# Token pooling of the gates in four column groups of TensorE, and the first expert's weights requested before the other choices are read

### Which function is being tuned?

```python
def _L1_ffn_ref(x, attn_w, attn_b, gate_w, gate_b, w1, b1, w2, b2):
    scores = x @ attn_w + attn_b                 # (2, 2304, 1)
    aw = jax.nn.softmax(scores, axis=1)          # over the 2304 tokens of a sample
    pooled = jnp.sum(x * aw, axis=1)             # (2, 256)
    gates = jax.nn.softmax(pooled @ gate_w + gate_b, axis=-1)
    _, idx = jax.lax.top_k(gates, K)             # 2 of 8 experts for each sample
    ...
    h = gelu(x @ w1[e] + b1[e]); eo = gelu(h @ w2[e] + b2[e])   # of the chosen experts
    return weighted sum of eo over the chosen experts
```

### Which lines change?

In `gates`, tile t of the tokens adds to the output row at partition 32 x (t mod 4), so that each sample has four partial rows, in four groups of 32 columns of TensorE. `pooled` is now 128 partitions high and cleared by GpSimd. The sum of the exponentials is spread to all partitions by a product with a 128x128 tile of ones ahead of the pooling, and VectorE takes its reciprocal then. VectorE scales the partial rows 0 and 32, ScalarE those at 64 and 96. The product that turns the row into columns now runs over 128 partitions and so adds the four partial rows as well. In `experts`, SyncE reads the first expert's number, requests its weights, and reads the other three numbers after that.

```diff
-        inv = sb("inv", [1, B])
-        pooled = sb("pooled", [1, B, D])
+        inv = sb("inv", [P, B])
+        NQ = P // DH
+        pooled = sb("pooled", [P, B, D])
...
             def _(pool):
                 nc.gpsimd.memset(ones[:, :], 1.0).then_inc(ones_ready, 1)
+                pool.wait_ge(ones_ready, 1)
+                nc.gpsimd.memset(pooled[:, :, :], 0.0).then_inc(pooled_clear, 1)
...
+                dve.wait_ge(inv_spread, 1)
+                nc.vector.reciprocal(inv[:, :], banks[:, 4, 0:B]).then_inc(inv_ready, 1)
+                dve.wait_ge(inv_ready, 1)
+                dve.wait_ge(pooled_clear, 1)
                 dve.wait_ge(pooled_done, 1)
-                link(nc.vector.reciprocal(inv[:, :], banks[0:1, 4, 0:B]))
-                for b in range(B):
-                    last = nc.vector.tensor_scalar(pooled[:, b, :], banks[0:1, 2 + b, 0:D], inv[:, b:b + 1], None, ALU.mult)
+                for q in range(NQ // 2):
+                    row = slice(q * DH, q * DH + 1)
+                    for b in range(B):
+                        last = nc.vector.tensor_scalar(pooled[row, b, :], banks[row, 2 + b, 0:D], inv[row, b:b + 1], None, ALU.mult)
                 last.then_inc(pooled_ready, 1)
...
                 last.then_inc(exp_done, 1)
+                act.wait_ge(inv_ready, 1)
+                act.wait_ge(pooled_clear, 1)
+                act.wait_ge(pooled_done, 1)
+                for q in range(NQ // 2, NQ):
+                    row = slice(q * DH, q * DH + 1)
+                    for b in range(B):
+                        last = nc.scalar.mul(pooled[row, b, :], banks[row, 2 + b, 0:D], inv[row, b:b + 1])
+                last.then_inc(pooled_act, 1)
...
                 pe.wait_ge(exp_done, 1)
+                nc.tensor.matmul(banks[:, 4, 0:B], ones[:, :], esum[:, :], start=True, stop=True).then_inc(inv_spread, 1)
                 for b in range(B):
-                    nc.tensor.matmul(banks[0:1, 4, b:b + 1], esum[:, b:b + 1], ones[:, 0:1], start=True, stop=True)
                     for t in range(TB):
-                        last = nc.tensor.matmul(banks[0:1, 2 + b, 0:D], e[:, b * TB + t:b * TB + t + 1], k.y[:, b * TB + t, :],
-                                                start=(t == 0), stop=(t == TB - 1))
+                        q = t % NQ
+                        last = nc.tensor.matmul(banks[q * DH:q * DH + 1, 2 + b, 0:D], e[:, b * TB + t:b * TB + t + 1], k.y[:, b * TB + t, :],
+                                                start=(t < NQ), stop=(t >= TB - NQ))
                 last.then_inc(pooled_done, 1)
                 pe.wait_ge(pooled_ready, 1)
+                pe.wait_ge(pooled_act, 1)
                 for b in range(B):
                     for j in range(CH):
-                        last = nc.tensor.matmul(banks[:, 5, b * CH + j:b * CH + j + 1], pooled[:, b, j * P:(j + 1) * P], ones[0:1, 0:1],
+                        last = nc.tensor.matmul(banks[:, 5, b * CH + j:b * CH + j + 1], pooled[:, b, j * P:(j + 1) * P], ones[:, 0:1],
                                                 start=True, stop=True)
...
-                chosen = [sp.value_load(k.chosen[0:1, n // TOPK, n % TOPK:n % TOPK + 1], min_val=0, max_val=NE - 1) for n in range(NX)]
+                def choice(n):
+                    return sp.value_load(k.chosen[0:1, n // TOPK, n % TOPK:n % TOPK + 1], min_val=0, max_val=NE - 1)
+
+                chosen = [choice(0)]
                 load(0, chosen[0])
+                chosen += [choice(n) for n in range(1, NX)]
```

More of the change, by code:

```diff
@@ L1875, in gates @@
         w_landed, ones_ready, dve_step = sem("w_landed"), sem("ones_ready"), sem("dve_step")
+        pooled_clear, inv_spread, inv_ready, pooled_act = sem("pooled_clear"), sem("inv_spread"), sem("inv_ready"), sem("pooled_act")
         part_ready, part_t, top_ready, top_cast, neg_ready = (
```

### What did one profiled run look like?

The page is one execution under the profiler, slowest core; times in us unless marked ns, Lnnn a source line. Parts: engine busy times, 40 slices in busy tenths (PEclk is TensorE's granted clock), DMA queues, the critical chain, the costliest instruction groups (busy, mean ns, idle before and its releaser), DMA issues. The chain is left out here.

```text
span 1501.1 us, 31689 instructions
## 1 busy us (share of the span) xinstructions
PE 1352.8 (90%) x10316; PEld 1209.7 (81%) x10316; DVE 993.4 (66%) x2272; ACT 725.9 (48%) x1952; POOL 367.9 (25%) x522
## 2 busy tenths in 40 slices
PE   3987999999799769989999899997599999999998
PEld 2986767777589659976668799994499999999998
DVE  4554988889689664457741688884356656666654
ACT  4454877778556325546531566661233333333332
POOL 2100222222121165003200455551122213122110
PEclk7897999999879979989999999998799999999999
DMA  6998778787211046024700000000400100200000
GB/s 214 281 341 273 242 238 266 229 265 251 71 53 53 1 162 193 10 68 117 162 1 0 5 0 2 1 0 1 113 1 0 57 22 21 78 1 0 12 22 31
DMA packets 100546, 144.84 MB, mean 96 GB/s; under 512 B 15194, under 2 KB 86170, under 8 KB 98914
## 3 DMA queue, kind: packets, MB, share of 16 engines
q1 hardware_dynamic: 88546, 105.64, 21.9%
q0 software_dynamic: 11904, 37.97, 9.1%
HBM read 97.71 MB, written 44.48 MB: 95 GB/s over the span
## 5 line engine op out<-in xcount | busy, mean ns | idle before, releaser
L2165 ACT ACTIVATE moe_hid<-banks,moe_b 128x384 f32<-128x384 f32 x192 | 111.7, 582 | 268.1 <-PE banks L121 268.0
L2206 DVE CAST moe_hid_hi<-moe_hid 128x384 fp32r<-128x384 f32 x192 | 106.4, 554 | 150.1 <-ACT moe_hid L2165 148.5
L778 ACT ACTIVATE na_probs<-banks,na_neg_max 96x252 f32<-96x252 f32 x384 | 174.5, 461 | 52.4 <-DVE na_neg_max L715 42.0
L715 DVE TENSOR_REDUCE na_neg_max<-banks 96x2 f32<-96x504 f32 x192 | 125.3, 670 | 28.4 <-PE banks L642 28.3
L119 PE MATMUL banks<-moe_y_hi,moe_w_hi 128*128 128x384 f32 x384 | 132.0, 344 | 12.2 <-DVE moe_w_lo L2230 12.1
L2208 DVE TENSOR_TENSOR moe_hid_lo<-moe_hid,moe_hid_hi 128x384 fp32r<-128x384 f32 x192 | 129.4, 674 | 6.7
L119 PE MATMUL banks<-moe_hid_hi,moe_w_hi 128*128 128x384 f32 x384 | 130.2, 339 | 0.0
L120 PE MATMUL banks<-moe_y_lo,moe_w_hi 128*128 128x384 f32 x384 | 129.9, 338 | 0.0
L121 PE MATMUL banks<-moe_y_hi,moe_w_lo 128*128 128x384 f32 x384 | 129.9, 338 | 0.0
L121 PE MATMUL banks<-moe_hid_hi,moe_w_lo 128*128 128x384 f32 x384 | 129.2, 336 | 0.0
L120 PE MATMUL banks<-moe_hid_lo,moe_w_hi 128*128 128x384 f32 x384 | 129.1, 336 | 0.0
(11 more groups left out here) (298 smaller groups left out, 3378.3 us busy)
## 6 DMA issues: line engine op xcount, KB each, us to landing
na_k<-k_parts SPq DMA_DIRECT2D x24, 672.0 KB, 8.1
k_w<-k_parts POOLq DMA_DIRECT2D x48, 288.0 KB, 6.9
na_v_w<-v_pad SPq DMA_DIRECT2D x96, 126.0 KB
q_parts<-qkv_qk SPq DMA_DIRECT2D x24, 384.0 KB, 3.5
k_parts<-qkv_qk SPq DMA_DIRECT2D x24, 384.0 KB, 4.1
na_q<-q_parts SPq DMA_DIRECT2D x24, 384.0 KB, 6.4
moe_raw_w<-in_w SPq DMA_DIRECT2D x8, 1024.0 KB
na_k<-k_parts POOLq DMA_DIRECT2D x12, 672.0 KB, 6.8
```

The costliest lines, as they stand in the source:

```text
L715: nc.vector.tensor_reduce(neg_max[:, c, 2 * p:2 * p + 2], banks[0:QT, S_BANK + p, 0:2 * KEYS].rearrange("p (e m) -> p e m", e=2), axis=AX. ...
L778: nc.scalar.activation(probs[:, p % 2, e, :], banks[0:QT, S_BANK + p, e * KEYS:(e + 1) * KEYS], ACT.Exp, bias=neg_max[:, c, h:h + 1], accu ...
L2165: nc.scalar.activation(hid[:, m % RAW, :], banks[:, H_BANK + m % 2, 0:GRP], ACT.Gelu, bias=b1[:, n, m:m + 1]).then_inc(h_act, 1)
L2206: nc.vector.tensor_copy(hid_hi[:, m % RING, :], hid[:, m % RAW, :]).then_inc(hid_hi_ready, 1)
```

### How fast was the old version?

| | before |
|---|---|
| time, median of 3 (range) | 1497.34 us (1495.02 to 1497.39) |
| the profiled execution: time, span | 1502.63 us, 1501.1 us |
| PE busy (share of the span) | 1352.8 us (90%) |
| DVE, ACT, POOL busy | 993.4, 725.9, 367.9 us |
| mean granted clock of TensorE | 0.943 |
| stage `gates` in the span | 1035.1 to about 1064.4 us |

### What was expected?

The gates were taken as a chain with one engine working at a time, the pooling its longest piece. Savings of 11.7 - 0.7 + 1.8 = 12.8 us gave 1484.5 us, between 1480.5 and 1490.0 in 8 cases of 10.

### What happened to the run time?

Faster: a run takes 0.69% less time than it did.

| | before | after |
|---|---|---|
| time, median of 7 runs each, compared side by side | 1494.9 us | 1485.12 us |
| lowest to highest | 1489.04 to 1497.39 us | 1481.75 to 1487.67 us |
| ratio, 95% interval | | 0.9931 [0.9909, 0.9952] |
| profiled execution: time, span | 1502.63, 1501.1 us | 1483.27, 1481.7 us |
| PE busy | 1352.8 us | 1336.4 us |

By the ratio the kernel is faster by 0.69%: 10.3 us of 1494.9, and 7.2 to 13.6 us by the interval; the two medians differ by 9.8 us.

The account below looks back on a forecast made before the run.

Parts of the forecast that it names:

- the forecast saving: Whole kernel: 11.7 us from the pooling, less 0.7 for scaling, plus 1.8 from three reads off the path, 12.8 us.
- the earlier weights: Start of the experts: three reads of about 0.6 us each leave the path ahead of the first weights, saving 1.8 us.
- the scaling: End of the gates: two more row scalings on VectorE, 0.43 us each, a reciprocal off the end; costs 0.7 us.
- that term: Pooling in the gates: 72 instructions, four side by side, 4.4 us at low clock; 6.2 us, saving 11.7.
- A second term: Product of the sums ahead of the pooling in the gates; the prediction gave it no cost of its own.
- the feared wait for the biases: Experts: first hidden activations wait for biases still requested after all four reads, so the earlier weights give nothing; within the 1498.0 us case.
- the strongest contrary case: Long matmuls do not overlap, scaling still costs 0.7 us, earlier weights give nothing: 1498.0 us; no chance of its own given.

### Why the time fell by 10 us, and why the forecast saving was somewhat too large

**The main cause.** The pooling over the tokens on TensorE, 72 matmul instructions of 256 columns each, one after the other, took 17.92 us. Spread over four column groups with neighbouring instructions in different groups, the same 72 took 6.96 us. That the number of groups does it is shown by the changed kernel with nothing but that number set from four to two: 10.28 us in place of 6.96 (and of 6.34, in the kernel with the pooling change alone). The kernel before, with one group and 17.92 us, differs also in the product of the sums, which stood between the two samples there and held their matmuls up by 0.05 us. With four groups filled in blocks of up to ten instructions, and everything else of the change in place, they took 11.82 us. The pooling change alone made the kernel 0.9942 [0.9915, 0.9969] of the time before; the whole change 0.9931 [0.9909, 0.9952]. In the traces the pooling and the product of the sums ahead of it lose 10.5 us, the earlier weights add 1.7 and the scaling takes 0.8 back.

**The rule behind it, as the trace counts it.** At full clock one instruction of a group follows the other after 0.216 us (before, 36 in 7.93 us, of which the last ran 0.38: (7.93 - 0.38) / 35), at half clock after 0.427 (the weight loads before begin that far apart). Call this a slot. These windows, each about one slot long, are from the kernel with the pooling change alone, where the columns are length, PE, PEld, granted clock and DMA:

```profile
1033.51:1033.73 0.21, 0.21 (x12) 0.09 (x8) 1.00 0.00 0
1033.73:1033.94 0.21, 0.21 (x12) 0.10 (x8) 1.00 0.00 0
1033.94:1034.15 0.21, 0.21 (x12) 0.09 (x8) 1.00 0.00 0
```

Every slot touches twelve matmuls, each recorded as 0.38 us long or a little more: four that end, four that start and four across the edges, so four start in each. The fullest group sets the time. The Trainium skill ("TensorE: Matmul & The Clock Gate", Part 3, "What picks the tile position") has the output's start partition choose the column tile; the runs agree: with the output rows at partitions 0, 32, 64 and 96 the 72 instructions took 6.96 us, at 0 and 32 they took 10.28.

**The size of that term was the step that missed.** The forecast took 72 instructions over four as 18 slots, 4.4 us of them at half clock: 6.2 us. It was 6.96, 0.8 us more, and two things were off. Eighteen tiles do not divide by four: two groups get five tiles of each sample, ten instructions, so the fullest group has 20 slots and not 18. And the clock stayed at half for longer. From the start of the pooling, granted clock in two stretches, 3.5 and 2.5 us long, of the kernel before:

```profile
1038.20:1041.70 3.50, 3.50 (x11) 0.50 0.02 5
1041.70:1044.20 2.50, 2.50 (x11) 0.82 0.00 0
```

of the kernel after:

```profile
1030.27:1033.77 3.50, 3.50 (x37) 0.50 0.02 5
1033.77:1036.27 2.50, 2.50 (x38) 0.69 0.00 0
```

and of the one with the pooling change alone:

```profile
1029.62:1033.12 3.50, 3.50 (x37) 0.50 0.02 5
1033.12:1035.62 2.50, 2.50 (x44) 0.94 0.00 0
```

A mean of 0.69 over 2.5 us, of 0.50 and 1.00, is 1.55 us at half clock, so 5.05 us in all after, 4.4 before and 3.8 with the pooling alone. Twenty slots then come out as measured: 5.05 us hold 11.8 slots, the other 8.2 take 1.77 us, and the last instruction runs some 0.16 us past its slot, together 6.98 us where 6.96 were measured; with 3.8 us the same count gives 6.36, and 6.34 were measured. How long the low clock lasts is thus luck: it added 0.3 us to this term here and would have taken 0.3 us off it in the kernel with the pooling change alone. A second term was put at nothing: the product of the sums, which now loads 128 columns of weights, holds the pooling up by 0.52 us (1029.75 to 1030.27) where it was 0.06 us (1038.14 to 1038.20). So where 11.7 us were forecast for this part, 10.50 came, 0.7 us less by the pooling and 0.46 by the product.

**The scaling.** It was forecast to cost 0.7 us more, since four partial rows of each sample must be scaled where there was one. TensorE's wait for it went from 1.15 to 1.96 us, so 0.81 us.

**The earlier weights.** Three register reads off the path were forecast as 1.8 us, 0.6 us each. From the first read to the transfer it was 2.67 us and is 1.01; the first activation comes 1.71 us sooner after the first read. With this part of the change alone it came 1.78 us sooner, though the biases are still requested after all the reads. Right to 0.1 us, and the feared wait for the biases did not arise. Only these stretches show it: the ratio of the pooling change alone, 0.9942, and that of the whole change, 0.9931, lie inside each other's intervals.

**The sum.** The changed stretches lose 10.50 - 0.81 + 1.71 = 11.4 us in the traces; 12.8 were forecast. The timed runs show 10.3 us, with 7.2 to 13.6 in the interval, which holds both figures. The forecast time of 1484.5 us lies closer to the measured 1485.12 than its saving deserves, and that is luck: it was reckoned from a median before of 1497.34 us, and with more runs that median is 1494.9. Without overlap of the matmuls, the strongest contrary case, the time was forecast as 1498 us; four ran side by side instead.

**Nothing was given back.** From the first activation of the experts to the end the six traces show 421.4 to 421.95 us, whenever the stage began.

### What carries over to other kernels?

A chain of matmuls with one output row leaves most of TensorE's columns unused. If the sum can be split into partial rows at partitions 0, 32, 64 and 96, and a product further down adds them anyway, four such matmuls run at once; send neighbours to different groups, and count the slots of the fullest group, not the mean. Price the tail too: each further partial row has to be evacuated, here 0.86 us for the step from two groups to four against 3.3 us saved; and a sum that every partial row needs, spread by a product of 128 columns, held the start up by 0.46 us more than before.

### What did the runs show of the hardware that was not expected?

- Matmuls do not wait in strict order across column groups. With the tiles dealt out in blocks of up to ten instructions for one group, a strict order would let the next group start only nine slots after a block of ten has begun, some 65 slots and 16 us in all. Measured were 11.82 us, of which about 4.4 us at half clock, so some 44 slots; the second group started six slots after the first, not nine. The clock of that run:

```profile
1021.15:1024.65 3.50, 3.50 (x13) 0.50 0.02 5
1024.65:1027.15 2.50, 2.50 (x18) 0.82 0.00 0
```

The changed kernel points the same way, if the two instructions of each product are issued next to each other, which the traces do not show: both go to one group, and still four started in each slot, where strict order would allow two. The Trainium skill ("TensorE: Matmul & The Clock Gate", Part 3, "The mechanism") has matmuls start in program order, with only weight loads pulled ahead; the 11.82 us and the second group's start after six slots do not agree with it, and the measurement decides. In that run three instructions of the first block were still waiting when the next group started; whether more can was not measured.
- The stretch at half clock after the start of the pooling was 3.8 to 5.3 us long in six runs of nearly the same preceding work, and did not go with the number of groups: 4.4 and 5.3 us (one group), 4.75 us (two), 5.05 and 3.8 us (four, in turn) and 4.4 us (four, in blocks). In a burst of 7 us this moves its length by 0.6 us.
- Stages that no kernel of this study changed let the gates begin anywhere from 1017.6 to 1035.1 us. Most of this scatter is there when the neighbourhood attention ends, less than halfway into the kernel: its last matmul of values starts at 398.8 us in the trace before, at 392.1 us after, and at 383.0 to 389.5 us in the other four. Why is not known.
